# Where the attention makes the diagonal of its input scales

## The chip, the cores and the metric

The kernel runs on one core of a Trainium2 chip. The metric is the device time of one execution in microseconds (us). Engines are named as in the profile: PE is TensorE's matmuls, PEld its weight loads, DVE is VectorE, ACT ScalarE, POOL GpSimd, SP the queue that issues the transfers.

## The reference

The model is one block of three residual layers over 32 sequences of 64 tokens with 512 features: a cross attention with int8-like weights and activations, a selective state-space layer (Mamba) and a ternary feed-forward layer. The change lies in the attention:

```python
def _qdq(x):
    s = jnp.maximum(jnp.max(jnp.abs(x), axis=-1, keepdims=True) / 127.0, 1e-08)
    return jnp.clip(jnp.round(x / s), -127.0, 127.0) * s
...
q = _qdq(x) @ _qdq(wq).T + bq
kv = cond @ wkv.T + bkv
k, v = jnp.split(kv, 2, axis=-1)
...
attn = jax.nn.softmax(jnp.einsum('bnhd,bmhd->bhnm', q, k) * scale, axis=-1)
o = jnp.einsum('bhnm,bmhd->bnhd', attn, v).reshape(B, N, C)
out = _qdq(o) @ _qdq(wp).T + bp
...
x = x + _L0_xattn_ref(_layernorm(x, axis=-1), ctx_2048, ...)
x = x + _L0_attn_ref(_layernorm(x, axis=-1), ...)
x = x + _L0_ffn_ref(_layernorm(x, axis=-1), ...)
```

There are 16 heads of 32 features, and each sequence has 256 context rows.

## The kernel before

The kernel runs `xattn`, `mamba`, `ffn_weights` and `ffn` one after the other. The attention (`xattn`, L85 to L701) takes about the first 790 us.

**Tiling.** The 2048 tokens are 16 units of 128 tokens, two sequences each. A unit has 8 blocks, i = 0 to 7: two sequences times four chunks of heads. Each engine has its own program, written out by hand as a function `unit(u)` that walks the blocks; units 1 to 14 run in a hardware loop of two units a turn. Engines meet through semaphores alone, and each engine takes its instructions in program order. So what sets the order around the change is the text of VectorE's `unit`.

**TensorE** in block i of unit u: scores of block i+1 (`scores`, L604), one eighth of the key and value projection of unit u+1 (`project_kv`, L591, in three parts of split float32), transposes of the probabilities of block i (`turn_p`, L616), values of block i-1 (`values`, L632). In between come, for unit u+1, the transposes of the quantised input (`turn_x`, L557, block 1), the spreading of the input scales (`spread_sx`, L566, block 3) and the query projection (L572, block 4), and for unit u-1 the transposes of its quantised output (`turn_o`, L640, block 2) and the output projection (L646, block 6). The first values matmul of a unit (in block 1) overwrites the PSUM sums of the last four blocks of the unit before, so it waits for `on_made`, the end of their evacuation.

**VectorE** in block i takes the row maxima of block i+1 (`maxima`, L355), and besides:

- block 0: `prepare(u + 1)`: layer norm (L331) and quantiser (`quantise`, L322 to L327) of the next unit's input into `xint`, then the diagonal `sdiag` = identity x input scales (L336). Then `evacuate(u - 1, 1)`: two reciprocals of the softmax sums (L363) and four multiplications from PSUM into `on` (L369).
- block 1: `normalise(u - 1)`: bias (L376) and quantiser of the output, into `oint`.
- block 4: the evacuation of the unit's own first half; block 5: `queries(u + 1)`, which makes `qT` (L345, L348); block 7: `residual(u - 1)`.

`sdiag` is read by one matmul a unit, `spread_sx` with a matrix of ones, which puts the token scales on all partitions; ScalarE copies them to `sxB` (L460), and `queries` multiplies with them.

**GpSimd** in each unit takes the context of the unit after the next: a cast of the loaded `ctx_raw` to its high part (L220) and the subtraction that gives the low part (L222). Later in the unit it copies `qT` into the block form that the scores need (`spread_q`, L242). The transfer of `ctx_raw` is issued by SP when the last part of a unit's key and value projection is done (L203, L204). Unit 14 is the last turn of the loop and has no context to split.

**ScalarE** takes the exponentials (L472), and copies keys, values and transposed probabilities out of PSUM (L447, L449, L481).

Of the kernel before, what the change touches and what calls it, by code (L numbers as in the profile page):

```python
# [29 lines left out]
class Chain:  # L30
# [5 lines left out]
    def link(self, ins):  # L36
        self.n += 1
        ins.then_inc(self.sem, 1)
        self.eng.wait_ge(self.sem, self.base + self.n)
# [45 lines left out]
def xattn(nc, io, c, xres, statsout, w):  # L85
# [6 lines left out]
    with ExitStack() as ctx:  # L92
# [175 lines left out]
        def _(dve):  # L268
# [51 lines left out]
            def quantise(row, scratch_max, s, inv, out):  # L320

                link(dve.tensor_reduce(scratch_max[:], row[:], AX.X, ALU.max, apply_absolute_value=True))  # L322
                link(dve.tensor_scalar(s[:], scratch_max[:], 1.0 / 127.0, 1e-8, ALU.mult, ALU.max))
                link(dve.reciprocal(inv[:], s[:]))
                link(dve.tensor_scalar(row[:], row[:], inv[:, 0:1], ROUND, ALU.mult, ALU.add))
                link(dve.tensor_scalar(row[:], row[:], ROUND + 127.0, ROUND - 127.0, ALU.min, ALU.max))
                return dve.tensor_scalar(out[:], row[:], ROUND, None, ALU.subtract)  # L327

            def prepare(u, first=False):

                link(dve.tensor_scalar(xn[:], xres[:, bass.ds(u, 1), :].rearrange("p a d -> p (a d)"),  # L331
                                       mv[:, bass.ds(u, 1), 0], rstd[:, bass.ds(u, 1)], ALU.subtract, ALU.mult))
                quantise(xn, xmax, sx, isx, xint).then_inc(xint_made, 1)
                if not first:
                    dve.wait_ge(sx_spread, u)
                dve.tensor_scalar(sdiag[:], c["ident"][:], sx[:, 0:1], None, ALU.mult).then_inc(sdiag_made, 1)  # L336

            def queries(u, first=False):

                dve.wait_ge(q_done, u + 1)  # L340
                dve.wait_ge(sxB_made, u + 1)
                if not first:
                    dve.wait_ge(qblk_made, u)
                for k in range(DC):
                    ins = dve.scalar_tensor_tensor(qT[:, k, :], psQ[:, k, :], swq[:, k:k + 1], sxB[:],  # L345
                                                   ALU.mult, ALU.mult)
                link(ins)
                dve.tensor_tensor(qT[:], qT[:], bqs[:].unsqueeze(2).to_broadcast([P, DC, P]), ALU.add).then_inc(qT_made, 1)  # L348

            def maxima(u, i):  # L350

                dve.wait_ge(s_done, u * BLK + i + 1)
                if not (type(u) is int and u * BLK + i < 2):
                    dve.wait_ge(exp_made, u * BLK + i - 1)
                dve.tensor_reduce(nmax[:, i % 2, :], psS[:, i % 2, :].rearrange("p (h k) -> p h k", h=2), AX.X,  # L355
                                  ALU.max, negate=True).then_inc(max_made, 1)

            def evacuate(u, b):

                dve.wait_ge(o_done, u * BLK + (b + 1) * DC)  # L360
                for hp in range(2):
                    r, e = slice(L * hp, L * hp + L), hp * (DH + 1)
                    ins = dve.reciprocal(rden[r, b], o_pairs[r, :, :, e + DH])  # L363
                link(ins)
                on_v = on[b * L:(b + 1) * L, :].rearrange("t (k q g e) -> t k q g e", k=2, q=DC, g=2)
                for hp in range(2):
                    r, e = slice(L * hp, L * hp + L), hp * (DH + 1)
                    for k in range(2):
                        ins = dve.tensor_tensor(on_v[:, k, :, hp, :], o_pairs[r, k, :, e:e + DH],  # L369
                                                rden[r, b, k, :].unsqueeze(2).to_broadcast([L, DC, DH]), ALU.mult)  # L370
                ins.then_inc(on_made, 1)

            def normalise(u):

                dve.wait_ge(on_made, 2 * u + 2)
                link(dve.tensor_tensor(on[:], on[:], bvB[:], ALU.add))  # L376
                quantise(on, omax, so, iso, oint).then_inc(oint_made, 1)

            def residual(u):

                dve.wait_ge(out_done, u + 1)
                dve.scalar_tensor_tensor(proj[:], psM[:], so[:, 0:1], swpB[:], ALU.mult, ALU.mult).then_inc(out_read, 1)
                dve.wait_ge(out_read, u + 1 + 1)
                link(dve.tensor_tensor(proj[:], proj[:], bpB[:], ALU.add))
                xu = xres[:, bass.ds(u, 1), :].rearrange("p a d -> p (a d)")
                link(dve.tensor_tensor(xu, xu, proj[:], ALU.add))
                dve.sem_inc(dve_turns, 1)
                dve.bn_stats(statsout[:, bass.ds(u, 1), :].rearrange("p a d -> p (a d)"), xu)

            def unit(u, before=True, after=True):  # L390
                for i in range(BLK):
                    if i < BLK - 1:
                        maxima(u, i + 1)
                    elif after:
                        maxima(u + 1, 0)
                    if i == 0 and after:
                        prepare(u + 1)
                    if i == 0 and before:
                        evacuate(u - 1, 1)
                    if i == 1 and before:  # L400
                        normalise(u - 1)
                    if i == 4:
                        evacuate(u, 0)
                    if i == 5 and after:
                        queries(u + 1)
                    if i == 7 and before:
                        residual(u - 1)
                    if not after and i in (2, 4, 6):
                        if i > 2:
                            dve.wait_ge(w["powers_made"], i // 2 - 1)  # L410
                        mamba_norm(dve, link, w, statsout, range(0, KNOWN), i // 2 - 1)

            prepare(0, True)
            queries(0, True)
            statistics(range(4, U))
            maxima(0, 0)
            unit(0, before=False)
            dve.wait_ge(rstd_made, 2)
            with dve.Fori(0, U // 2 - 1) as i:
                ch.enter(i, 2 * 17)  # L420
                for p in range(2):
                    unit(2 * i + 1 + p)
            ch.leave(U // 2 - 1)
            unit(U - 1, after=False)
            evacuate(U - 1, 1)
            normalise(U - 1)
# [331 lines left out]
def mamba_norm(dve, link, w, statsin, units, step):  # L758

    v = slice(units.start, units.stop)  # L760
    mv, st = w["mv"], w["small"]
    veps, rstd, rms, rr, gain, shift = (st[:, n, v] for n in range(6))
    if step == 0:
        for u in units:
            ins = dve.bn_aggr(mv[:, u, :], statsin[:, u, :])
        link(ins)
        dve.tensor_scalar(veps, mv[:, v, 1], 1e-5, None, ALU.add).then_inc(w["sums_made"], 1)
    if step == 1:
        link(dve.tensor_tensor(rms, rstd, rstd, ALU.mult))
        link(dve.tensor_tensor(rms, rms, mv[:, v, 1], ALU.mult))  # L770
        dve.tensor_scalar(rms, rms, 1e-5, None, ALU.add).then_inc(w["sums_made"], 1)
        dve.tensor_scalar(gain, rstd, 1.0, None, ALU.add)
        link(dve.tensor_scalar(mv[:, v, 0], mv[:, v, 0], -1.0, None, ALU.mult))
        dve.tensor_tensor(shift, rstd, mv[:, v, 0], ALU.mult)
    if step == 2:
        link(dve.tensor_tensor(rr, rr, rstd, ALU.mult))
        link(dve.tensor_tensor(mv[:, v, 1], rr, mv[:, v, 0], ALU.mult))
# [1165 lines left out]
```

## Time and profile before

| | |
|---|---|
| three runs | 2176.01, 2179.44, 2179.88 us |
| median | 2179.44 us |
| the profiled execution | 2179.02 us |
| its span | 2177.2 us |
| granted clock of TensorE, mean | 0.94 |
| TensorE busy (matmul) | 1840.7 us, 85% |
| VectorE busy | 1609.9 us, 74% |
| GpSimd busy | 1150.1 us, 53% |

All numbers of the trace are of that one execution. Times in it count from the start of the span. In a timeline row the first number is the start, the second the duration, both in us, then engine, line, operation, what it writes and reads, shapes, and in brackets how long the engine was idle before it and who released it. A duration of VectorE includes the time for which an instruction that has started cannot go on. A granted clock of 1.00 is 2.4 GHz.

### The profile page before, as it was taken

Reading aid. Unit: us, or ns where it says so; the run is one execution under the profiler, and the core shown is the slowest. Engines: PE = TensorE matmul, PEld = TensorE weight load, DVE = VectorE, ACT = ScalarE, POOL = GpSimd, SP = SyncE. Lnnn points to the kernel's source line nnn. Section 1 sums busy time; section 2 is a strip of 40 time slices with the busy share of each in tenths; the row PEclk is TensorE's granted clock in tenths of the full one; section 3 lists DMA queues with packets and bytes.
Section 4 is the critical chain, followed back from the end, with each engine's and each line's share of the span. In section 5 each row is a group of like instructions: output and inputs, shape, how many; then the busy total and the mean of one; then the engine's idle time right before and its main releaser. Section 6 shows DMA issues by size and latency. Waiting matters only on the chain. (4 is left out here: it accounts for less than half of the span.)

```text
span 2177.2 us, 28186 instructions
## 1 busy us (share of the span) xinstructions
PE 1840.7 (85%) x8877; PEld 1426.5 (66%) x8910; DVE 1609.9 (74%) x2028; ACT 1221.2 (56%) x2569; POOL 1150.1 (53%) x601
## 2 busy tenths in 40 slices
PE   5898999998999976788989898988989886288787
PEld 4787888887888854576767667766767664144443
DVE  5555445455545455999999999999999996777775
ACT  2333333333333346685776858585776853777775
POOL 3222112122111024888897979888897993244442
PEclk9899999999999988999999999999999998599998
DMA  7010000010000012020110202020010401300000
GB/s 265 2 38 20 19 19 19 19 39 19 19 19 19 8 70 81 0 81 1 42 39 12 71 1 80 1 68 14 24 58 4 155 0 55 129 10 14 19 14 20
DMA packets 27423, 86.59 MB, mean 40 GB/s; under 512 B 4408, under 2 KB 5696, under 8 KB 23616
## 3 DMA queue, kind: packets, MB, share of 16 engines
q1 hardware_dynamic: 27328, 85.45, 10.9%
q8 instruction: 44, 0.72, 0.1%
q14 instruction: 51, 0.42, 0.1%
HBM read 80.98 MB, written 4.46 MB: 39 GB/s over the span
## 5 line engine op out<-in xcount | busy, mean ns | idle before, releaser
L938 POOL TENSOR_TENSOR hs<-duT,bc 128x1024 f32<-128x1024 f32 x256 | 598.2, 2364 | 28.5 <-PE psY L1276 26.7
L1276 PE MATMUL psY<-hs,half_ident 128*128 128x256 f32 x2048 | 502.1, 398 | 109.7 <-DVE hs L1035 109.7
L1276 PEld LDWEIGHTS psY<-hs,half_ident 128*128 128x128 f32 x2048 | 403.3, 199 | 196.5 <-DVE hs L1035 129.2
L1128 ACT ACTIVATE psA<-dtT,decay 128x252 f32<-128x252 f32 x1024 | 423.5, 459 | 0.2
L1027 DVE TENSOR_TENSOR_SCAN psA<-psA,hs 128x1024 f32<-128x1024 f32 x160 | 365.9, 2287 | 14.2 <-ACT psA L1128 8.4
L355 DVE TENSOR_REDUCE nmax<-psS 128x2 f32<-128x512 f32 x128 | 88.3, 691 | 276.7 <-PE psS L604 276.2
L472 ACT ACTIVATE prob<-psS,nmax 128x256 f32<-128x256 f32 x256 | 107.2, 470 | 311.8 <-DVE nmax L355 311.7
L955 POOL TENSOR_TENSOR hs<-hs,bc 128x1024 f32<-128x1024 f32 x96 | 233.5, 2432 | 74.7 <-DVE hs L1027 74.7
L242 POOL COPY qblk<-qT 32x512 f32<-32x512 f32 x64 | 38.8, 606 | 397.6 <-DVE qT L348 395.6
L1027 DVE TENSOR_TENSOR_SCAN hs<-psA,hs 128x1024 f32<-128x1024 f32 x96 | 218.8, 2279 | 0.0
L1298 PE MATMUL psP<-xnT,winT 128*128 128x256 f32 x928 | 213.8, 384 | 5.1 <-DVE uT L1014 2.7
L1298 PEld LDWEIGHTS psP<-xnT,winT 128*128 128x128 f32 x928 | 177.5, 193 | 36.1 <-DVE zs L998 5.3
L1035 DVE TENSOR_TENSOR hs<-psA,bc 128x1024 f32<-128x1024 f32 x160 | 195.0, 1219 | 4.2
L632 PE MATMUL psO<-val,probT 128*128 128x66 f32 x1024 | 133.3, 274 | 40.5 <-DVE on L369 40.3
L1124 ACT COPY psA<-nil 128x16 f32<-128x16 f32 x256 | 44.3, 173 | 214.1 <-DVE hs L1035 199.7
L632 PEld LDWEIGHTS psO<-val,probT 128*128 128x128 f32 x1024 | 127.4, 196 | 44.0 <-DVE on L369 43.4
L1570 POOL TENSOR_TENSOR hg<-hh,g3B 128x512 f32<-128x512 f32 x64 | 81.3, 1271 | 127.0 <-DVE hh L1626 68.8
L604 PE MATMUL psS<-kT,qblk 128*128 128x256 f32 x512 | 146.1, 411 | 0.0
L220 POOL CAST ctx_hi<-ctx_raw 128x2048 fp32r<-128x2048 f32 x16 | 32.4, 2026 | 192.9 <-DMA ctx_raw<-in_ctxT 192.9
L1290 PE MATMUL psO<-woutT,zs 128*128 128x512 f32 x256 | 116.1, 593 | 1.4 <-DVE xres L1049 0.9
L591 PE MATMUL psK<-ctx_hi,wkv_hi 128*128 128x512 f32 x256 | 92.3, 488 | 16.0 <-DVE wkv_lo L276 16.0
L1819 PE MATMUL psG<-w0b,aT 128*128 128x512 bf16 x241 | 68.6, 397 | 38.7 <-DVE hh L1626 35.3
(230 smaller groups left out, 3233.4 us busy)
## 6 DMA issues: line engine op xcount, KB each, us to landing
bc<-ssm_rows SPq DMA_DIRECT2D x64, 512.0 KB, 4.2
ctx_raw<-in_ctxT SPq DMA_DIRECT2D x16, 1024.0 KB, 4.8
w_raw<-in_w SPq DMA_DIRECT2D x2, 4096.0 KB, 18.2
xres<-in_x SPq DMA_DIRECT2D x4, 1024.0 KB, 15.0
winT<-in_win SPq DMA_DIRECT2D x1, 4096.0 KB, 12.4
winT<-in_w SPq DMA_DIRECT2D x1, 4096.0 KB, 15.5
out_x<-out_row SPq DMA_DIRECT2D x16, 256.0 KB, 2.0
wkv_raw<-in_wkvT SPq DMA_DIRECT2D x2, 1024.0 KB, 10.6
```

Of the source, the lines that this page charges most:

```text
L472: ins = act.activation(prob[:, i % 2, j, :], psS[:, i % 2, j * LC:(j + 1) * LC], ACT.Exp, bias=nmax[:, i % 2, j:j + 1])
L591: ins = pe.matmul(psK[:, k % 2, :], still.bitcast(F32R), moving.bitcast(F32R), start=(n + m == 0), stop=(n == 2 and m == DC - 1))
L604: ins = pe.matmul(psS[:, i % 2, j * LC:(j + 1) * LC], qblk[p][:, k, b, 2 * j:2 * j + 2, :].rearrange("p h t -> p (h t)"), kT[p][:, k, b * ...
L632: ins = pe.matmul(o_pairs[:, q // DC, q % DC, :], probT[:, i % 2, 2 * j + m, :], val[p][:, 2 * b + m, 2 * q:2 * q + 2, :].rearrange("p h e ...
L938: pool.tensor_tensor(hs[:, s % RING], duT[:, s // 4, :].unsqueeze(1).to_broadcast([P, NQ, TG]), bc[:, 0, q * NQ:(q + 1) * NQ, :], ALU.mult ...
L955: pool.tensor_tensor(h, h, bc[:, 1, q * NQ:(q + 1) * NQ, :], ALU.mult).then_inc(hc2_made, 1)
L1027: dve.tensor_tensor_scan(b if s in POOLED else a, a, b, 0.0, ALU.mult, ALU.add).then_inc(scan_made, 1)
L1035: dve.tensor_tensor(hs[:, s % RING], psA[:, s % 2].rearrange("p n b t -> p n (b t)"), bc[:, 1, q * NQ:(q + 1) * NQ, :], ALU.mult).then_inc ...
L1128: ins = act.activation(psA[:, s % 2, n, :, 1:L], d, ACT.Exp, scale=decay[:, k, m:m + 1])
L1276: ins = pe.matmul(psY[:, k % 2, 0:TG], half[:], hs[:, s % RING, n, :], start=False, stop=(SUMMED.index(s) % 4 == 3 and n == NQ - 1))
L1290: ins = pe.matmul(psO[:], zs[p][:, k, a * P:(a + 1) * P], w["wout"][:, k, :], start=(k == 0), stop=(k == EC - 1))
L1298: ins = pe.matmul(out, w["win"][:, m, k * P:(k + 1) * P], xnT[:, m, :], start=(m == 0), stop=(m == DC - 1))
```

## The change

The diagonal is taken out of `prepare` and becomes a function of its own, `scale_diagonal`. In a unit it is called in block 2 (the third), behind that block's maxima, and no longer in block 0, between the quantiser and the evacuation. For unit 0, ahead of the loop, it stays where it was.

```diff
-            def prepare(u, first=False):
+            def prepare(u):
 
                 link(dve.tensor_scalar(xn[:], xres[:, bass.ds(u, 1), :].rearrange("p a d -> p (a d)"),
                                        mv[:, bass.ds(u, 1), 0], rstd[:, bass.ds(u, 1)], ALU.subtract, ALU.mult))
                 quantise(xn, xmax, sx, isx, xint).then_inc(xint_made, 1)
+
+            def scale_diagonal(u, first=False):
                 if not first:
                     dve.wait_ge(sx_spread, u)
                 dve.tensor_scalar(sdiag[:], c["ident"][:], sx[:, 0:1], None, ALU.mult).then_inc(sdiag_made, 1)
...
                     if i == 1 and before:
                         normalise(u - 1)
+                    if i == 2 and after:
+                        scale_diagonal(u + 1)
                     if i == 4:
                         evacuate(u, 0)
...
-            prepare(0, True)
+            prepare(0)
+            scale_diagonal(0, True)
             queries(0, True)
```

The first place is VectorE in the loop, from the quantiser's last step over the evacuation to the maxima of block 2. In these rows `x2` is a count, and rows named ISA or REGISTER_ALU are the queue's own steps. Before:

```order
L327 TENSOR_SCALAR xint<-xn 128x512
L336 TENSOR_SCALAR sdiag<-ident,sx 128x128
L360 ISA
L363 RECIPROCAL rden<-psO 64x8 x2
L39 REGISTER_ALU
L369 TENSOR_TENSOR on<-psO,rden 64x4x32 x4
L352 REGISTER_ALU
L354 REGISTER_ALU
L355 TENSOR_REDUCE nmax<-psS 128x2
```

And now (lines behind the new function are two higher):

```order
L327 TENSOR_SCALAR xint<-xn 128x512
L362 ISA
L365 RECIPROCAL rden<-psO 64x8 x2
L39 REGISTER_ALU
L371 TENSOR_TENSOR on<-psO,rden 64x4x32 x4
L354 REGISTER_ALU
L356 REGISTER_ALU
L357 TENSOR_REDUCE nmax<-psS 128x2
```

The evacuation stands right behind the quantiser. The second place is VectorE from the end of normalise (its quantiser's last step, into `oint`) to the maxima of block 4. Before:

```order
L327 TENSOR_SCALAR oint<-on 128x512
L352 REGISTER_ALU
L355 TENSOR_REDUCE nmax<-psS 128x2
L352 REGISTER_ALU
L355 TENSOR_REDUCE nmax<-psS 128x2
```

And now:

```order
L327 TENSOR_SCALAR oint<-on 128x512
L354 REGISTER_ALU
L357 TENSOR_REDUCE nmax<-psS 128x2
L338 TENSOR_SCALAR sdiag<-ident,sx 128x128
L354 REGISTER_ALU
L357 TENSOR_REDUCE nmax<-psS 128x2
```

The diagonal stands between two maxima, behind normalise. On the other engines nothing moves.

## Rows read from the trace of the kernel before

**Rows 1.** Waits, 97 to 749 us: engine, line, releaser; us in total, times, longest

```profile
PE psO L632 <- DVE on L369: 40.3, 13, 3.2
```

**Rows 2.** Timeline, one unit: start us, us, engine, line, what [idle before it]

```profile
393.87 0.43 DVE L326 TENSOR_SCALAR xn<-xn 128x512 f32<-128x512 f32 x1
...
393.97 2.08 POOL L220 CAST ctx_hi<-ctx_raw 128x2048 fp32r<-128x2048 f32 x1 [13.31 <-DMA ctx_raw<-in_ctxT]
394.07 1.00 PE L632 MATMUL psO<-val,probT 128*128 128x66 f32 x8
394.33 2.00 DVE L327 TENSOR_SCALAR xint<-xn 128x512 bf16<-128x512 f32 x1
...
396.12 4.61 POOL L222 TENSOR_TENSOR ctx_lo<-ctx_raw,ctx_hi 128x2048 fp32r<-128x2048 f32 x1
396.25 4.58 DVE L336 TENSOR_SCALAR sdiag<-ident,sx 128x128 f32<-128x128 f32 x1
...
398.57 0.60 PE L616 MATMUL psT<-ident,prob 128*128 128x128 f32 x4
400.75 0.42 DVE L363 RECIPROCAL rden<-psO 64x8 f32<-64x8 f32 x2
401.20 1.00 DVE L369 TENSOR_TENSOR on<-psO,rden 64x128 f32<-64x128 f32 x4
...
402.25 1.98 PE L632 MATMUL psO<-val,probT 128*128 128x66 f32 x8 [3.08 <-DVE on L369]
```

**Rows 3.** Groups by line, 80 to 760 us: count | busy us, mean ns | idle

```profile
L336 DVE TENSOR_SCALAR sdiag<-ident,sx 128x128 f32<-128x128 f32 x14 | 51.3, 3661 | 0.0
```

**Rows 4.** Timeline of VectorE and GpSimd, a unit of the other kind

```profile
629.74 1.89 POOL L220 CAST ctx_hi<-ctx_raw 128x2048 fp32r<-128x2048 f32 x1 [13.06 <-DMA ctx_raw<-in_ctxT]
...
629.75 2.16 DVE L326 TENSOR_SCALAR xn<-xn 128x512 f32<-128x512 f32 x1
631.94 4.69 DVE L327 TENSOR_SCALAR xint<-xn 128x512 bf16<-128x512 f32 x1
636.55 0.27 DVE L336 TENSOR_SCALAR sdiag<-ident,sx 128x128 f32<-128x128 f32 x1
```

**Rows 5.** Windows: length; busy (x) of PE, PEld, DVE, ACT, POOL; clock; DMA share; GB/s

```profile
97.53:143.83 46.30, 43.20 (x253) 37.40 (x252) 21.87 (x40) 16.95 (x36) 9.18 (x7) 0.96 0.07 23
143.83:190.73 46.90, 43.73 (x255) 37.46 (x254) 24.63 (x44) 16.81 (x35) 8.94 (x7) 0.96 0.07 24
190.73:614.13 423.40, 395.11 (x2280) 339.52 (x2288) 221.72 (x396) 151.77 (x316) 82.14 (x54) 0.96 0.06 22
614.13:659.51 45.38, 42.12 (x255) 36.33 (x254) 24.72 (x44) 16.71 (x35) 8.95 (x7) 1.00 0.06 23
659.51:706.50 46.99, 43.84 (x255) 37.63 (x255) 24.60 (x44) 16.88 (x35) 9.16 (x7) 0.96 0.06 22
706.50:748.51 42.01, 41.96 (x255) 36.37 (x255) 18.90 (x44) 17.09 (x35) 2.42 (x4) 1.00 0.00 0
```

**Rows 6.** Timeline, start of the kernel: a subtraction with two SBUF inputs, twice

```profile
9.18 4.50 POOL L222 TENSOR_TENSOR ctx_lo<-ctx_raw,ctx_hi 128x2048 fp32r<-128x2048 f32 x1
...
11.71 4.12 DVE L276 TENSOR_TENSOR wkv_lo<-wkv_raw,wkv_hi 128x2048 fp32r<-128x2048 f32 x1 [9.89 <-ACT wkv_hi L435]
...
25.63 2.29 DVE L276 TENSOR_TENSOR wkv_lo<-wkv_raw,wkv_hi 128x2048 fp32r<-128x2048 f32 x1
```

**Rows 7.** Timeline and one line's durations: one PSUM, one SBUF input

```profile
1199.55 4.68 POOL L938 TENSOR_TENSOR hs<-duT,bc 128x1024 f32<-128x1024 f32 x2
...
1201.50 2.30 DVE L1027 TENSOR_TENSOR_SCAN psA<-psA,hs 128x1024 f32<-128x1024 f32 x1 [0.80 <-ACT psA L1128]
...
L1035 DVE TENSOR_TENSOR hs<-psA,bc x160: 1204/1224/1226, 849.9 to 1819.4; 128x1024 f32<-128x1024 f32 x160
```

**Rows 8.** Timeline, two starts 0.01 us apart

```profile
487.49 0.43 DVE L326 TENSOR_SCALAR xn<-xn 128x512 f32<-128x512 f32 x1
...
487.50 2.16 POOL L220 CAST ctx_hi<-ctx_raw 128x2048 fp32r<-128x2048 f32 x1 [13.23 <-DMA ctx_raw<-in_ctxT]
```

## The prediction

> **What bounds the kernel now.** The change touches the attention alone, so the views are read for its part of the span, up to about 790 us. First the waits: from 97 to 749 us TensorE waits in its own queue for one thing only, the values matmul (L632) for VectorE's evacuation (L369), 13 times, 40.3 us in all, never more than 3.2 [rows 1]. So TensorE sets the pace, with one hole per unit.
>
> Then the timeline of one unit, to see who makes the hole [rows 2]. The reader is to see the chain on VectorE ahead of the evacuation. GpSimd starts its cast of the next context at 393.97, when the transfer has landed, and then its subtraction at 396.12, which ends at 400.73. The quantiser's last step (L327) takes 2.00 us and ends at 396.33, just behind the cast. The diagonal (L336), a 128x128 scaling, starts at 396.25 and takes 4.58 us: it ends 0.1 us after GpSimd's subtraction. The same instruction takes 0.27 us in another unit [rows 4]. So nothing is computed in these 4.3 us: the instruction stands behind GpSimd. The evacuation follows at 400.75 and ends at 402.20; the values matmul starts at 402.25, though TensorE was ready for it at 399.17, the end of its transposes (L616).
>
> Nothing else holds the evacuation back: the matmuls whose sums it reads ended at 395.07 [rows 2].
>
> Of the 14 diagonals between 80 and 760 us 11 are of the long kind: the group has 51.3 us [rows 3], and 11 x 4.58 + 3 x 0.28 is 51.2. Two of the three short ones (in the units at 159 and 630 us) are short for a bad reason: there the cast starts just ahead of the quantiser's step L326, at 630 by 0.01 us, so that L326 waits for the cast (2.16 us) and L327 gets the wait for the subtraction (4.69) [rows 4]. The evacuation is as late as ever. The third is in the last turn of the loop, which has no cast and no subtraction. It is the model of what the change can reach.
>
> **What the change does, part by part.** It adds and removes no instruction and touches no transfer. One multiplication per unit goes from between quantiser and evacuation to behind the third row maximum. Its wait for the previous diagonal's use was met a whole unit earlier at either place.
>
> *The place that it leaves.* With the diagonal gone, the evacuation's two reciprocals start at about 396.35 and its four multiplications end some 1.45 us later, at 397.8, if neither waits for GpSimd. That is 1.4 us ahead of TensorE's 399.17, so the hole closes and the bound is TensorE itself. What they would cost beside GpSimd no row shows directly. Low end: nothing. An instruction of VectorE that reads one tensor in PSUM and one in SBUF, as L369 does, ran 2.30 us across two of GpSimd's operations, and L1035, of the same kind, shows 1204 to 1226 ns over 160 of them, with GpSimd busy for most of that stretch [rows 7]. High end: 4.4 us, the whole wait, as the diagonal has it. I take nothing: L369 is nearest in its operands to these rows, the diagonal differs from it by reading and writing SBUF alone. A gain below nothing is excluded, since no work is saved.
>
> The Trainium skill ("SBUF — State Buffer", Who interferes with whom) has the same division: one SBUF input outside the two-port modes does not contend with GpSimd. It gives the low end, and would make the sum the one below. No row here shows it for the reciprocal.
>
> *What that gives back.* Not only the 3.1 us. The matmuls behind the hole run slower for a while: those of L632 take 1.98 us in place of 1.00 [rows 2]. So I do not add up holes but compare whole turns. From one copy of the queries to the next the last turn takes 42.01 us at a granted clock of 1.00, TensorE busy for 41.96 of it [rows 5]. The 13 turns before it take 46.30 + 46.90 + 423.40 + 45.38 + 46.99 = 608.97 us, 46.84 each, at 0.96 for the most part (the level in them goes from 2.4 to 1.2 GHz after the hole and comes back). Two are of the bad kind, 46.90 and 45.38. The other 11 take 608.97 - 92.28 = 516.69. At 42.01 each they would take 462.11: **54.6 us less**. In the two bad ones only the diagonal's own start-to-start, 0.2 us, goes: 0.4 us together. The first unit has no evacuation behind its diagonal, and TensorE's matmuls cover its 0.3 us: nothing.
>
> *The wait that moves on.* In the new order the first instruction that meets GpSimd's subtraction is the addition of the bias in normalise (L376), with two SBUF inputs. At the start of the kernel such a subtraction took 4.12 us, ending 2.15 us behind GpSimd's at 13.68, and 2.29 us when GpSimd was idle [rows 6]. So it does wait. It would be ready at about 398.6, behind the second row maximum, and would start at 400.7: 2.1 us. The steps of normalise behind it take 3.2 us, to 404.0. Who waits for that? The transposes of the output (L640), which TensorE reaches at about 406.5 by its own pace, and the third maximum, whose softmax TensorE needs at about 411. Both have over 2 us of cover, so I cost it at nothing. Without that cover it would be 2.1 us a unit.
>
> The Trainium skill (same page and section) says this too, against the change: an instruction with two SBUF inputs contends with a GpSimd one that reads SBUF. By it the wait is moved rather than removed, and the sum stays if the cover holds.
>
> *The place that it goes to.* Behind the third maximum, at about 404.7, GpSimd is idle (its next work is the copy of the queries, some 20 us later), so the diagonal takes 0.28 us. TensorE wants it at the end of the fourth block, after 411. VectorE waits there for scores anyway. Nothing.
>
> **The sum.** The profiled execution took 2179.02 us (span 2177.2), 0.4 under the median of the three runs. 2179.02 - 54.6 - 0.4 = 2124.0, on the median's footing 2124.4. I say **2124 us**, a gain of 2.5%.
>
> **What the rivals say.**
>
> *A. The race goes the other way more often.* Whether a unit gains hangs on whether the cast starts before or behind L326. Behind, in eleven of 13: by 0.10 us in [rows 2], by 0.01 in [rows 8]; ahead in two [rows 4]. These are hundredths of a microsecond, set by a transfer's landing. Each unit that falls over costs back about 4.96 - 0.2 = 4.8 us. Against a shift: the transfer starts at the end of a unit's last context projection, the quantiser a few matmuls later, both from TensorE, and the change moves neither. With six bad units: 2124 + 19 = 2143. With none: 2124 - (4.89 + 3.37 - 0.4) = 2116. With ten or more: above 2162.
>
> *B. The evacuation takes the wait itself*, being the first behind L327. Then each unit gains only 0.2 us: 2179.4 - 13 x 0.2 = 2177. For it speaks that the wait passed from instruction to instruction in [rows 4]; against it [rows 7].
>
> *C. Slower: the denser TensorE is granted less clock.* Its work per turn is 42.0 us at clock 1.00. If the loop ran below 42.0/46.84 = 0.90 on average, the turns would be longer than now; at 0.85 they take 49.4, 2.6 more each, and the kernel 2179 + 13 x 2.6 = 2213. Against it: the last turn has no hole and shows 1.00 [rows 5].
>
> *D. The order does not change in the loop.* The order of instructions shows that it does. 2179.
>
> **How the numbers follow.** Forecast (up to six bad units): 0.82. A beyond that: 0.09. B: 0.05. C: 0.02. D and a fault in how I read the hole: 0.02. The range takes in no bad unit and six, and the spread of the runs (2176 to 2180), so 2114 to 2144. What this kernel can tell from no change is about 0.2%, 4.4 us. Faster 0.91 (forecast and A), same 0.07 (B, D), slower 0.02.
>
> **What would show it.** In the changed profile the wait of L632 for the evacuation should be gone but in two or three units, the turns between query copies should be 42.0 us at 1.00, the diagonal always 0.28, and the bias addition about 2.8 in place of 0.69, in the units where L327 takes 2.00. The evacuation should start 0.1 us behind L327 and take its 1.45. If its first instruction takes over 4 us, B holds; if L327 takes 4.7 in most units, A; if the turns are free of waits but longer than 42, C.

## The result

The changed kernel takes 2134.16 us (median of four runs, 2128.63 to 2136.35) against 2179.66 for the kernel before, run beside it: a ratio of 0.9785, 95% interval 0.977 to 0.9799. That is faster by 2.15% by this ratio, and by 45.5 us from median to median; 2124 had been forecast, in a range of 2114 to 2144. The profiled execution took 2136.35 us (span 2134.6), 42.7 less than that of before.

### The profile page after: what moved, and what is told of

Same layout as the page of the kernel before. It is cut to its first block and busy times, and to the rows that moved or that the text cites. A ratio compares the mean times of both kernels' runs of the same rounds, so it can differ in the third digit from the quotient of the medians.

```text
span 2134.6 us, 28186 instructions
## 1 busy us (share of the span) xinstructions
PE 1822.6 (85%) x8877; PEld 1414.9 (66%) x8910; DVE 1589.9 (74%) x2028; ACT 1219.9 (57%) x2569; POOL 1149.9 (54%) x601
## 5 line engine op out<-in xcount | busy, mean ns | idle before, releaser
L637 PE MATMUL psO<-val,probT 128*128 128x66 f32 x1024 | 129.4, 269 | 12.1 <-DVE on L371 11.9
L609 PE MATMUL psS<-kT,qblk 128*128 128x256 f32 x512 | 139.6, 396 | 0.0
L637 PEld LDWEIGHTS psO<-val,probT 128*128 128x128 f32 x1024 | 124.5, 192 | 13.4 <-DVE on L371 12.9
L596 PE MATMUL psK<-ctx_hi,wkv_hi 128*128 128x512 f32 x256 | 86.4, 462 | 15.9 <-DVE wkv_lo L276 15.9
```

What stands on the lines that cost most here:

```text
L609: ins = pe.matmul(psS[:, i % 2, j * LC:(j + 1) * LC], qblk[p][:, k, b, 2 * j:2 * j + 2, :].rearrange("p h t -> p (h t)"), kT[p][:, k, b * ...
L637: ins = pe.matmul(o_pairs[:, q // DC, q % DC, :], probT[:, i % 2, 2 * j + m, :], val[p][:, 2 * b + m, 2 * q:2 * q + 2, :].rearrange("p h e ...
```

## The profile after

Lines behind the new function are two higher in the attention, so the values matmul is L637 and the bias addition L378. "The race" below is the one of rival A: it is won when VectorE's L326 starts ahead of GpSimd's cast of the context, and lost when the cast starts first. First the waits of the changed kernel from 97 to 749 us (total, times, longest), which answers [rows 1]:

```profile
PE psO L637 <- DVE on L371: 11.9, 4, 3.0
```

Four waits are left of 13. The groups of VectorE from 80 to 740 us (busy us, mean ns; idle before):

```profile
L327 DVE TENSOR_SCALAR xint<-xn 128x512 bf16<-128x512 f32 x14 | 37.1, 2648 | 0.5
...
L378 DVE TENSOR_TENSOR on<-on,bvB 128x512 f32<-128x512 f32 x15 | 29.9, 1991 | 0.5
...
L338 DVE TENSOR_SCALAR sdiag<-ident,sx 128x128 f32<-128x128 f32 x14 | 3.9, 277 | 0.0
```

The diagonal has gone from a mean of 3661 ns [rows 3] to 277, its own length. The quantiser's last step has 37.1 us: 9 x 2.00 + 4 x 4.67 + 0.43 is 37.1, so four races were lost. The bias addition, 0.69 us by itself, has a mean of 1991 ns: in the won turns it is what now stands behind GpSimd.

One turn in which the race is won, the timeline of all engines:

```profile
368.14 0.43 DVE L326 TENSOR_SCALAR xn<-xn 128x512 f32<-128x512 f32 x1
368.22 2.10 POOL L220 CAST ctx_hi<-ctx_raw 128x2048 fp32r<-128x2048 f32 x1 [13.29 <-DMA ctx_raw<-in_ctxT]
...
368.61 1.99 DVE L327 TENSOR_SCALAR xint<-xn 128x512 bf16<-128x512 f32 x1
...
370.40 4.63 POOL L222 TENSOR_TENSOR ctx_lo<-ctx_raw,ctx_hi 128x2048 fp32r<-128x2048 f32 x1
370.52 0.41 DVE L365 RECIPROCAL rden<-psO 64x8 f32<-64x8 f32 x2
...
370.97 1.00 DVE L371 TENSOR_TENSOR on<-psO,rden 64x128 f32<-64x128 f32 x4
...
372.72 2.86 DVE L378 TENSOR_TENSOR on<-on,bvB 128x512 f32<-128x512 f32 x1
...
372.84 0.60 PE L621 MATMUL psT<-ident,prob 128*128 128x128 f32 x4
...
373.28 1.00 PE L637 MATMUL psO<-val,probT 128*128 128x66 f32 x8
...
378.65 0.28 DVE L338 TENSOR_SCALAR sdiag<-ident,sx 128x128 f32<-128x128 f32 x1
...
379.31 0.39 PE L645 MATMUL psM<-identb,oint 128*128 128x128 bf16 x4
```

The reader is to see the evacuation (L365, L371) run through at 370.52 to 371.97, with lengths of 0.41 and 1.00, as without company [rows 2], while GpSimd's subtraction runs from 370.40 to 375.03. TensorE's transposes end at 373.44, and the values matmul follows without a gap. The bias addition waits until 375.03 and takes 0.55 more.

And one that is lost:

```profile
541.13 1.89 POOL L220 CAST ctx_hi<-ctx_raw 128x2048 fp32r<-128x2048 f32 x1 [13.18 <-DMA ctx_raw<-in_ctxT]
541.17 2.13 DVE L326 TENSOR_SCALAR xn<-xn 128x512 f32<-128x512 f32 x1
...
543.10 4.62 POOL L222 TENSOR_TENSOR ctx_lo<-ctx_raw,ctx_hi 128x2048 fp32r<-128x2048 f32 x1
543.33 4.67 DVE L327 TENSOR_SCALAR xint<-xn 128x512 bf16<-128x512 f32 x1
...
547.92 0.41 DVE L365 RECIPROCAL rden<-psO 64x8 f32<-64x8 f32 x2
...
549.43 1.11 PE L637 MATMUL psO<-val,probT 128*128 128x66 f32 x8 [2.96 <-DVE on L371]
```

The cast starts 0.04 us ahead of L326, L326 waits for it, L327 for the subtraction, and the evacuation is as late as in [rows 4].

The windows between the starts of the query copies, columns as in [rows 5]:

```profile
97.80:139.09 41.29, 41.29 (x253) 36.05 (x252) 19.73 (x40) 16.77 (x36) 9.24 (x7) 1.00 0.07 26
139.09:184.25 45.16, 42.14 (x254) 36.32 (x254) 24.68 (x44) 16.71 (x35) 8.94 (x7) 1.00 0.08 24
184.25:478.57 294.32, 293.95 (x1774) 254.72 (x1780) 157.14 (x308) 116.99 (x246) 64.17 (x42) 1.00 0.07 25
478.57:525.40 46.83, 43.79 (x255) 37.66 (x254) 24.69 (x44) 16.82 (x35) 8.94 (x6) 0.96 0.07 22
525.40:572.36 46.96, 43.94 (x256) 37.65 (x256) 24.67 (x44) 16.96 (x36) 8.94 (x7) 0.96 0.06 22
572.36:614.29 41.93, 41.88 (x254) 36.27 (x254) 22.45 (x44) 16.63 (x35) 9.10 (x6) 1.00 0.07 25
614.29:661.21 46.92, 43.88 (x255) 37.58 (x255) 24.70 (x44) 16.88 (x35) 8.94 (x7) 0.96 0.07 22
661.21:703.24 42.03, 41.98 (x255) 36.37 (x255) 18.89 (x44) 17.09 (x35) 2.42 (x4) 1.00 0.00 0
```

The 13 turns have 563.4 us in place of 609.0. The nine won ones have 377.5, 41.95 each, at a clock of 1.00; the four lost ones (45.16, 46.83, 46.96, 46.92) have 185.9. The last row is the turn without a cast, 42.03 (42.01 before).

## Experiments

Unless said otherwise the edits are to the changed kernel. Each ratio is to runs of the kernel before that were taken beside the run; their medians are 2180.1 to 2184.05 us. A "turn" is the time between the starts of two query copies, and the "first unit" is what stands ahead of the second copy.

### The cast held back until the quantiser is done

```diff
                 if not (type(u) is int and u < 2):
                     pool.wait_ge(qblk_made, u - 1)
+                    pool.wait_ge(xint_made, u)
```

> The changed kernel, with GpSimd's cast of the next context held until VectorE's quantiser of this unit is done, so that the race between cast and L326 can't be lost. If a lost race is what keeps four of the 13 turns long (45.2, 46.8, 47.0 and 46.9 us in the changed kernel's profile, 185.9 together), all 13 take 42.0 and no values matmul waits for the evacuation: 2136 - 17.9 = 2118 us, between 2114 and 2121. The subtraction then ends some 0.6 us later and the bias addition waits longer, some 4 us; if that matters the turns are longer than 42.1. If instead the long turns have another cause, the time stays at 2132 to 2136.

Measured: 2112.68 us (2111.97 to 2118.16), ratio 0.9677 (0.9626 to 0.9729). The window from the second query copy to the last, 14 turns:

```profile
90.48:678.10 587.62, 586.94 (x3541) 508.84 (x3553) 313.47 (x612) 235.45 (x490) 118.33 (x82) 1.00 0.07 23
```

41.97 us a turn, TensorE busy for all but 0.7 us of 587.6. So lost races were all that kept turns long. It came out 5 us under the expectation, which had left the first unit out. In the changed kernel the quantiser stands behind GpSimd there too, TensorE waits 4.8 us for `xint`, and the granted clock from 70 to 80 us is 0.66; here TensorE doesn't wait for `xint` from 60 us on, and the clock is 1.00 in that stretch. The second query copy starts at 90.5 us, not at 97.8.

The bias addition now waits longer, up to 4.9 us:

```profile
400.92 1.89 POOL L221 CAST ctx_hi<-ctx_raw 128x2048 fp32r<-128x2048 f32 x1 [14.34 <-DVE xint L328]
...
402.89 4.56 POOL L223 TENSOR_TENSOR ctx_lo<-ctx_raw,ctx_hi 128x2048 fp32r<-128x2048 f32 x1
403.08 4.92 DVE L379 TENSOR_TENSOR on<-on,bvB 128x512 f32<-128x512 f32 x1
...
410.12 0.43 DVE L328 TENSOR_SCALAR oint<-on 128x512 bf16<-128x512 f32 x1
...
410.80 0.39 PE L646 MATMUL psM<-identb,oint 128*128 128x128 bf16 x4
```

Quantised output at 410.55, wanted by TensorE at 410.80: the cover is used up but for 0.2 us, and the turns have not grown.

### The old order, the cast held until the diagonal is made

In the kernel before, with its order on VectorE as it was, the same line with `sdiag_made` in place of `xint_made`.

> The kernel before, its order of instructions on VectorE untouched; only GpSimd's cast is held until the diagonal is made. If the diagonal costs what it does because it stands behind GpSimd's subtraction, it takes 0.28 us everywhere, the evacuation comes at once behind it, the turns take 42.0 us, and the time is that of the run with the cast behind the quantiser, 2118 us (2114 to 2121): the whole gain of the change and more without the change. If the place of the diagonal in VectorE's order is the cost by itself, it stays at 2176 to 2180.

Measured: 2114.81 us (2113.25 to 2115.7), ratio 0.9682 (0.9632 to 0.9731). In the groups of VectorE the bias addition has taken over the wait, and the diagonal costs its length:

```profile
L377 DVE TENSOR_TENSOR on<-on,bvB 128x512 f32<-128x512 f32 x16 | 41.3, 2580 | 0.5
...
L337 DVE TENSOR_SCALAR sdiag<-ident,sx 128x128 f32<-128x128 f32 x14 | 3.9, 280 | 0.0
```

In seven of the 13 turns it is the bias addition that stands behind GpSimd; it takes 4.9 to 5.0 us there. In the other six it starts first, and then GpSimd is the one that waits: the subtraction takes 4.9 to 5.1 us in place of 4.56, and a later step of normalise stands behind it.

```profile
237.47 0.69 DVE L377 TENSOR_TENSOR on<-on,bvB 128x512 f32<-128x512 f32 x1
237.52 5.07 POOL L223 TENSOR_TENSOR ctx_lo<-ctx_raw,ctx_hi 128x2048 fp32r<-128x2048 f32 x1
...
239.31 3.57 DVE L326 TENSOR_SCALAR on<-on,iso 128x512 f32<-128x512 f32 x1
```

All 13 turns take 41.4 to 42.2 us. With GpSimd held back, the two orders of VectorE are 2.1 us apart (2114.81 here, 2112.68 in the experiment above), and the second query copy alone starts 2.6 us later here. So the place of the diagonal in VectorE's order is worth nothing by itself once the cast is held back. The change is worth the wait for GpSimd that it takes away ahead of the evacuation; holding GpSimd back gives the same and more.

### The diagonal behind the evacuation, in the first block

```diff
                     if i == 0 and before:
                         evacuate(u - 1, 1)
+                    if i == 0 and after:
+                        scale_diagonal(u + 1)
                     if i == 1 and before:
                         normalise(u - 1)
-                    if i == 2 and after:
-                        scale_diagonal(u + 1)
```

> The changed kernel with the diagonal in the first block again, but behind the evacuation. It meets GpSimd's subtraction there, waits some 2.9 us (from 397.8 to 400.7 in the clock of the unit shown of before) and holds the second row maxima by as much; their softmax is then ready at about 402.5, and TensorE needs it at 404.9. So if what counts is only what stands ahead of the evacuation, the time is that of the changed kernel, 2128 to 2137 by how many races are lost. If what counts is that the diagonal is away from GpSimd's work altogether, most of the gain is lost: turns of about 45 us, 2165 or more.

Measured: 2129.66 us (2119.07 to 2135.2), ratio 0.9732 (0.9677 to 0.9788), with three lost races in the trace. VectorE in a won turn:

```profile
155.19 2.00 DVE L327 TENSOR_SCALAR xint<-xn 128x512 bf16<-128x512 f32 x1
...
157.55 1.00 DVE L371 TENSOR_TENSOR on<-psO,rden 64x128 f32<-64x128 f32 x4
158.58 3.12 DVE L338 TENSOR_SCALAR sdiag<-ident,sx 128x128 f32<-128x128 f32 x1
```

The diagonal still waits, 3.12 us now, and holds the second row maxima, and this turn takes 41.9 us, as the won ones of the changed kernel do. What counts is what stands ahead of the evacuation; the third block is one good place of several.

### The race lost on purpose, first try

VectorE waits ahead of L326 until GpSimd has reached its cast (a wait on the counter that GpSimd raises just before it).

> The changed kernel with VectorE held ahead of L326 until GpSimd has reached its cast, so that the race is lost in every turn. If a turn gains only where the race is won, L327 takes 4.7 us in all 13 turns, each takes 45.2 to 47.0 us as the lost ones do now (46.4 on average over the six seen), 603 in all against 609 before, and up to 0.2 more for the new wait: 2173 to 2178 us, nearly the whole gain gone with the diagonal still in its new place. If the order alone makes the gain: 2128 to 2137.

Measured: 2158.33 us (2151.3 to 2166.09), ratio 0.9891 (0.9837 to 0.9946). The edit did not do what it was for: the counter goes up before the cast has started, and VectorE won the race in six turns all the same, by 0.00 to 0.08 us. So the 2173 to 2178 us that were expected were not put to the test.

```profile
PE psO L641 <- DVE on L375: 21.1, 7, 3.1
```

Seven waits, and the profiled execution took 2151.3. As a dose it is still of use: 0 lost in the first experiment, 4 in the changed kernel and 7 here go with 2113, 2136 and 2151 us; the first of these has also 7 us less in the first unit, without which it would stand at 2120. The second trace of the changed kernel, further down, has 2 lost and 2131.5 us.

### The race lost on purpose, for certain

```diff
                 link(dve.tensor_scalar(row[:], row[:], inv[:, 0:1], ROUND, ALU.mult, ALU.add))
+                if cast is not None:
+                    dve.wait_ge(ctx_hi_made, cast)
                 link(dve.tensor_scalar(row[:], row[:], ROUND + 127.0, ROUND - 127.0, ALU.min, ALU.max))
```

`cast` is `u + 2` in `prepare`; one more increment of the counter stands at the end of GpSimd's program for the last turn.

> The changed kernel with L326 held until GpSimd's cast is done. Holding VectorE until GpSimd merely reached its cast lost the race in 7 of 13 turns and gave 2151 us in the profiled execution; here it must be lost in every turn, since either L326 or L327 meets the subtraction. If a lost race costs the whole gain of a turn, the values matmul waits about 3.1 us in all 13 turns (some 3.6 where L326 is the one that waits), the turns take 46.9 us or a little more, and the time is that of the kernel before, 2176 to 2188 us, with the diagonal in its new place and 0.28 us long. If the new place has a worth of its own, it stays under 2165.

Measured: 2188.87 us (2180.64 to 2195.38), ratio 1.0034 (1.0015 to 1.0054), so slightly slower than the kernel before, and 1 us above what was expected. Waits, and the quantiser's last step:

```profile
PE psO L640 <- DVE on L374: 42.2, 13, 3.4
...
DVE xn L329 <- POOL ctx_hi L220: 26.3, 13, 2.2
...
L330 DVE TENSOR_SCALAR xint<-xn 128x512 bf16<-128x512 f32 x14 | 61.1, 4366 | 0.5
```

61.1 us are 13 x 4.67 and one of 0.43: all lost. TensorE waits in all 13 turns, 42.2 us, and they take 47.2 each on average (before: 46.8), since L326 is now held until the cast's end has been signalled. The diagonal is in its new place and gains nothing.

### The old order, the subtraction in halves

```diff
-                pool.tensor_tensor(ctx_lo[p].bitcast(F32R), ctx_raw[p], ctx_hi[p], ALU.subtract).then_inc(ctx_split, 1)
+                for m in range(2):
+                    part = slice(m * DC // 2, (m + 1) * DC // 2)
+                    ins = pool.tensor_tensor(ctx_lo[p][:, part].bitcast(F32R), ctx_raw[p][:, part], ctx_hi[p][:, part], ALU.subtract)
+                ins.then_inc(ctx_split, 1)
```

> The kernel before with GpSimd's subtraction issued as two of half the width, and nothing else. If an instruction of VectorE waits for the GpSimd instruction that is under way, and gets in ahead of the next, the diagonal waits 2.3 us less (2.3 in place of 4.6), the hole shrinks from 3.1 to 1.0 us in won and lost turns alike, and the turns take 43.0 to 43.6: 609 - 13 x 3.6 = 562, so some 47 us less, and 2 to 5 more from the first unit: 2127 to 2132 us. If VectorE waits until GpSimd is idle, nothing changes: 2176 to 2182.

Measured: 2144.53 us (2135.66 to 2150.3), ratio 0.9813 (0.9771 to 0.9856), 12 us above the top of what was expected. In a won turn it went as expected: the diagonal waits for one half, and TensorE for 0.92 us.

```profile
435.75 2.42 DVE L339 TENSOR_SCALAR sdiag<-ident,sx 128x128 f32<-128x128 f32 x1
...
438.54 1.00 DVE L372 TENSOR_TENSOR on<-psO,rden 64x128 f32<-64x128 f32 x4
...
439.59 0.66 PE L635 MATMUL psO<-val,probT 128*128 128x66 f32 x4 [0.92 <-DVE on L372]
```

Such turns take 43.1 to 43.3 us. But in a lost turn the quantiser's step waits for the first half and the diagonal, coming behind it, for the second:

```profile
345.30 2.51 DVE L330 TENSOR_SCALAR xint<-xn 128x512 bf16<-128x512 f32 x1
347.74 2.37 DVE L339 TENSOR_SCALAR sdiag<-ident,sx 128x128 f32<-128x128 f32 x1
...
351.53 1.75 PE L635 MATMUL psO<-val,probT 128*128 128x66 f32 x8 [3.06 <-DVE on L372]
```

The hole is 3.06 us as ever, and the four lost turns take 46.9 to 48.4. The expectation had let only one instruction wait. In these turns one instruction of VectorE gets in between two of GpSimd's, and the next one waits again, as L327 and the diagonal do around cast and subtraction in [rows 2]. The first unit gained 0.7 us only.

### The new order, the subtraction in quarters

The same edit with four parts, in the changed kernel.

> The changed kernel with the subtraction in four parts of some 1.2 us. No waiting of VectorE is then longer than 1.9 us (the cast), so that the evacuation ends before TensorE needs it whoever wins the race: all turns 42.0 us, no wait of the values matmul, the first unit some 5 us shorter: 2111 to 2116 us, as with the cast held back. If VectorE doesn't get in between two instructions of GpSimd, the races are lost as in the changed kernel: 2119 to 2137.

Measured: 2118.63 us (2116.85 to 2120.01), ratio 0.9705 (0.9676 to 0.9734), 3 us above the expectation. The values matmul:

```profile
L640 PE MATMUL psO<-val,probT 128*128 128x66 f32 x1016 | 127.8, 269 | 0.1
```

Its idle time before is 0.1 us: no hole, though three of the 13 races were lost. All turns take 41.3 to 42.1. The 6 us to the kernel with the cast held back are the first unit: the second query copy starts at 96.3 us, and there at 90.5.

### Both kernels again

> The kernel before once more, for its trace. From the start of the last query copy (748.5 us) to the end the profiled execution of before took 1428.7 us, the changed kernel 1431.4, and the four experiments 1430.2 to 1433.1. If the 2.7 us that the changed kernel gives back behind the attention are the scatter of that part between executions, another execution of before shows 1430 to 1433 as well; if the shorter attention costs them, it shows 1428.7 within 0.5 again.

The kernel before took 2177.72 us, with five races lost in place of two and turns of 45.4 to 48.2 either way: in this kernel the race makes no difference. Behind the last query copy it took 1430.1 us. That is at the edge of the range for scatter and outside that for 1428.7, so 1.4 of the 2.7 us are seen to be scatter, and the rest stays open.

> The changed kernel once more, for a second trace and more executions. The race between cast and L326 was lost in 2 and 5 of 13 turns in the two traces of the kernel before and in 4 in that of the changed one. If it is chance with about one in four lost, this trace has 1 to 6 lost turns of 45.2 to 48.3 us and won ones of 42.0, and each execution is 2117 us plus 4.8 for each lost turn, give or take 3: 2120 to 2145, with executions some 5 us apart from one another. If the change has moved the race, 4 is typical and all executions lie at 2133 to 2139.

The changed kernel took 2128.68 us (2119.2 to 2132.13), ratio 0.9733 (0.9701 to 0.9766). Its profiled execution, 2131.54 us, lost two races: turns of 46.99 and 48.17, the others 41.3 to 42.1. By the expectation two lost races should have given 2123.6 to 2129.6 us, so this is 2 us more than it allowed. Executions lie up to 13 us apart, and the two traces of this kernel lost four and two: the count changes from execution to execution. So does the gain: 0.977 to 0.9799 in the first measurement and 0.9701 to 0.9766 here do not overlap. Over the traces with the cast free to race, the old order lost 2, 5 and, with halves, 4 of 13; the new one lost 4 and 2, and 3 each with the diagonal behind the evacuation and with quarters: 11 of 39 and 12 of 52. Nothing here shows that the change moved the race.

## Why the prediction was right, and where it was off

**The cause of the hole.** Right. The diagonal stood behind GpSimd's subtraction; away from it, it takes 0.28 us, and with GpSimd held back it does so in its old place too.

**The evacuation beside GpSimd costs nothing.** Right. This was the open choice between nothing and 4.4 us; both of its parts keep their length inside the subtraction, and their means over the attention are unchanged (203 and 284 ns). Rival B is out. The rule of the Trainium skill ("SBUF — State Buffer", Who interferes with whom), that one SBUF input outside the two-port modes does not contend, agrees with these rows, that of the reciprocal with its one PSUM input included.

**Whole turns in place of holes.** Right. The last turn's 42.01 us was the model, and won turns take 41.95. Adding up eleven holes of 3.1 us, 34 us, would have left out over a third of the 54.6 in the sum.

**The wait that moves on.** Right in kind and size: 2.86 us against "about 2.8". It was moved, not removed. But the cover was less than the prediction gave. In the won turn shown, the quantised output is ready at 378.13 us and TensorE takes it at 379.31. In the clock of the unit shown of before (25.7 us later) that is 403.9 and 405.0, where the prediction had 404.0 and 406.5; so the cover is 1.2 us and not over 2. It held, and with the cast held back it held by 0.2 us.

**The count of lost races.** This is the term that was mis-sized, and with it the number. The sum took 11 won turns of 13 from one execution. The profiled execution after the change lost four. The sum had 462.1 us for eleven won turns and 91.9 for two lost ones, 554.0 together; measured were 377.5 for nine and 185.9 for four, 563.4: 9.4 us more. The first unit took 0.3 us more, and the part behind the attention 2.7 (1431.4 us from the last query copy to the end, 1428.7 before). 2124.0 + 9.4 + 0.3 + 2.7 = 2136.4, and it took 2136.35. The seven counts have a mean of 3.3; with that in the sum it would have been 2130. Rival A's price of 4.8 a turn was about right: 4.5 in this trace, 5.6 in the second one. The range took in up to six lost races, and four came; where inside it the time would fall was left to chance.

**The 2.7 us behind the attention.** These were not in any term. Over all eleven traces the stretch takes 1428.7 to 1434.5 us, with the kernel before at 1428.7 and 1430.1, and the kernel with the longest attention at 1433.4. So it does not simply follow the length of the attention. But the six highest are all of the new order: its seven traces have a mean of 1432.7, the four of the old order one of 1429.8. If the order had no part in this, so uneven a split would come up in 2 of 330 ways to deal the places, so chance alone is a poor account of it. The new order may cost up to some 3 us there; no run was made to find where, and the cause stays open.

**Rivals C and D.** Out. C: the won turns run at a granted clock of 1.00. D: the diagonal (L338) stands at 378.65 in the turn shown, behind normalise.

## What to carry to other kernels

When one cheap VectorE instruction shows a duration many times its usual one, look at what GpSimd runs until the moment it ends. Then ask which instruction is next in line for that wait and who needs it. Better than moving the instruction is to start GpSimd's long operation when the urgent ones are through: in the old order one wait on a counter that was there took 65 us off 2180, where the move took 45 in one measurement and 55 in the other, and it ends the race. And where a gain hangs on a race of hundredths of a microsecond, count its outcomes in more than one trace.

## What was not expected of the hardware

- A longer hole can cost more than its length, through the clock, and the same hole doesn't always cost the same. In the halves experiment holes of 0.92 us made turns of 43.1 to 43.3, little more than 42.0 and the hole. Holes of 3.0 us made a turn of 45.2 at a granted clock of 1.00 over the turn, and turns of 46.8 to 47.0 at 0.96, as the windows of the changed kernel show, and in its second trace one of 48.2 at 0.93: TensorE falls from 2.4 to 1.2 GHz behind some of these holes and not behind others.
- In these traces VectorE gets one instruction in between two of GpSimd's, and its next one waits again. With the subtraction in halves, two of VectorE's instructions in a row each waited for one half (2.51 and 2.37 us).
- GpSimd waits as well as VectorE. Where the bias addition started 0.05 us ahead of the subtraction, it took its 0.69 us and the subtraction 5.07 in place of 4.56.
